# First layer's down products, first FFN call and scan inputs from whole fp32 operands

## What was changed

The down products of all four layer-0 calls take the gated hidden values and the weights as whole fp32 (`w0_down`, no split), with the hidden values as the stationary operand, 128 tokens at a time; the result has tokens on the partitions, so that the copy and the transposes at the end of a call (`end0_scalar`, `end0_tensor`) are gone. The first call's up products, its router's logits and the scans' q, forget, v and gate inputs take whole fp32 operands too (`xT_whole`, `raw0`, `wt_in_rows`). The orders of all four compute engines are written anew.

```diff
+WHOLE_NORMS = [0, 2, 3]
...
-SPLIT0 = [(0, 2), (2, 4), (4, 8), (8, 14), (14, 2 * H0), (2 * H0, 2 * H0 + 4), (2 * H0 + 4, 3 * H0)]
-SPLIT0_BY = ["vector", "vector", "gpsimd", "vector", "gpsimd", "vector", "gpsimd"]
+SPLIT0 = [(0, 2), (2, 4), (4, 8), (8, 14), (14, 2 * H0)]
+SPLIT0_BY = ["vector", "vector", "gpsimd", "vector", "gpsimd"]
+DOWN0_IN = [(0, 4), (4, H0)]
...
 TENSOR_ORDER = in_order("""
-    idle.5:0 norm.0:0 norm.1:0 idle.5:1-2 route.0:0 route.1:0 up0.0:0-1 idle.5:3-5 up0.0:2 route.0:1 idle.5:6 up0.0:3
-    spread0.0:0 up0.0:4 idle.5:7 up0.0:5-6 idle.5:8 up0.0:7 down0.0:0 up0.0:8-10 up0.1:0 route.1:1 down0.0:1-2
-    up0.1:1 spread0.1:0 up0.1:2 down0.0:3 up0.1:3-4 down0.0:4-5 up0.1:5 end0.0:0 turn.0:0 idle.5:9 up0.1:6-8
-    idle.5:10-11 turn.0:1 norm.2:0 down0.1:0 up0.1:9-10 scan.0:0-3 down0.1:1 scan.0:4-5 down0.1:2-3 scan.0:6-7
-    down0.1:4-5 scan.0:8-9 end0.1:0 scan.0:10 idle.0:0 idle.6:0 scan.0:11 norm.3:0 scan.0:12-13 scan.1:0-1 scan.0:14
...
+    idle.5:0-4 norm.0:0 idle.5:5 route.0:0 norm.1:0 up0.0:0-1 route.1:0 up0.0:2 route.0:1 up0.0:3 idle.5:6-7 up0.0:4-5
+    idle.5:8 up0.0:6-7 route.1:1 spread0.0:0 up0.0:8 turn.0:0 up0.0:9-10 down0.0:0 up0.1:0 down0.0:1-2 up0.1:1
+    down0.0:3 up0.1:2 down0.0:4-5 up0.1:3 idle.5:9 up0.1:4 idle.5:10 up0.1:5 idle.5:11 spread0.1:0 turn.0:1 up0.1:6
+    norm.2:0 down0.1:0 up0.1:7-8 scan.0:0-1 down0.1:1 scan.0:2 up0.1:9 scan.0:3-4 up0.1:10 scan.0:5 down0.1:2
+    scan.0:6-7 down0.1:3-5 scan.0:8-11 idle.0:0 norm.3:0 scan.0:12 idle.6:0 scan.0:13 scan.1:0-1 scan.0:14 scan.1:2
...
-LOW0_POOL = [(0, 2, 4), *[tuple(range(G0))] * (CALLS0 - 1)]
...
-        w0_hi = sb("w0_hi", [P, 3 * H0, P], F32R)
-        w0_lo = sb("w0_lo", [P, 3 * H0, P], F32R)
+        w0_hi = sb("w0_hi", [P, 2 * H0, P], F32R)
+        w0_lo = sb("w0_lo", [P, 2 * H0, P], F32R)
+        w0_down = sb("w0_down", [P, H0, P])
         w1_hi = sb("w1_hi", [P, 2 * H1, P], F32R)
         w1_lo = sb("w1_lo", [P, 2 * H1, P], F32R)
-        wt_hi = sb("wt_hi", [P, 4, P], F32R)
-        wt_lo = sb("wt_lo", [P, 4, P], F32R)
+        wt_in_rows = sb("wt_in_rows", [P, 4, P])
...
-            nc.scalar.activation(xT_hi[:, c, :], side(c), ACT.Copy).then_inc(norms[c]["scalar"], 1)
+            rows_ = (xT_whole if n in WHOLE_NORMS else xT_hi)[:, c, :]
+            nc.scalar.activation(rows_, side(c), ACT.Copy).then_inc(norms[c]["scalar"], 1)
...
             if k == 0:
+                if n in WHOLE_NORMS:
+                    wait_turned_hi(pe, n)
+                    for t in range(T):
+                        last = mm(side(c)[:, t * E:(t + 1) * E], xT_whole[:, c, cut(t)], wgate[:, m, :])
+                    last.then_inc(done["tensor"], 1)
+                    return
                 wait_turned(pe, n)
...
-                if step == "gate in":
-                    last = mm3(b, wt_hi[:, n, :], wt_lo[:, n, :], *z)
-                else:
-                    pe.wait_ge(wt_in[1], 16)
-                    pe.wait_ge(wt_low, 1)
+                if step != "gate in":
+                    wait_turned_hi(pe, NORM_OF_SCAN + c)
+                    pe.wait_ge(wt_in[0], 16)
                     pe.wait_ge(wt_done, len(TURN_V))
-                    last = mm3_turned(pe, NORM_OF_SCAN + c, b, wt_hi[:, n, :], wt_lo[:, n, :], *z)
+                last = mm(b, wt_in_rows[:, n, :], z)
             elif step == "v":
                 for t in range(T):
-                    last = mm3(b[:, cut(t)], z[0][:, cut(t)], z[1][:, cut(t)], wt_hi[:, 0, :], wt_lo[:, 0, :])
+                    last = mm(b[:, cut(t)], z[:, cut(t)], wt_in_rows[:, 0, :])
             elif step == "gate":
                 pe.wait_ge(s, SCAN_S["gate in"])
+                pe.wait_ge(wt_in[1], 16)
                 for t in range(T):
                     last = mm(b[:, cut(t)], gG[:, cut(t)], wt_all[:, 0, :])
...
         def up0_tensor(pe, i, t):
             n, c = H0 * i + t, norm_chunk(NORM_OF_CALL[i])
             xh, xl = xT_hi[:, c, :], xT_lo[:, c, :]
+            need(pe, f_hp, n - 1)
             if i == 0:
+                if t == 0:
+                    wait_turned_hi(pe, NORM_OF_CALL[0])
+                for k, (low, _) in enumerate(SPLIT0):
+                    if low == 2 * t:
+                        pe.wait_ge(w0_in[k], 16)
+                for k in range(2):
+                    last = mm(half_of(UP[n % 2], k), raw0[:, (2 * t + k) * P:(2 * t + k + 1) * P], xT_whole[:, c, :])
+                last.then_inc(f_up, 1)
+                return
+            if i == 1:
                 wait_w0(pe, [2 * t])
-
-            need(pe, f_hp, n - 1)
             gate = half_of(UP[n % 2], 0), w0_hi[:, 2 * t, :], w0_lo[:, 2 * t, :], xh, xl
             mm3_turned(pe, NORM_OF_CALL[i], *gate) if t == 0 else mm3(*gate)
             mm3(half_of(UP[n % 2], 1), w0_hi[:, 2 * t + 1, :], w0_lo[:, 2 * t + 1, :], xh, xl).then_inc(f_up, 1)
...
-        def down0_scalar(act, i, g):
-            G, w = G0 * i + g, width(g)
-            act.wait_ge(f_h, G + 1)
-            need(act, f_down, G + 1 - RING)
-            nc.scalar.activation(h_hi[:, G % RING, 0:w], hid[:, G % HIDS, 0:w], ACT.Copy).then_inc(f_hi, 1)
-
-        def down0_gpsimd(pool, i, k):
-            low_part0(pool, nc.gpsimd, i, LOW0_POOL[i][k], f_lo_p)
-
-        def low_part0(eng, engine, i, g, done):
-            G, w = G0 * i + g, width(g)
-
-            eng.wait_ge(f_hi, G + 1)
-            engine.tensor_tensor(h_lo[:, G % RING, 0:w], hid[:, G % HIDS, 0:w], h_hi[:, G % RING, 0:w].bitcast(F32),
-                                 ALU.subtract).then_inc(done, 1)
-
         def down0_tensor(pe, i, g):
             G = G0 * i + g
             if g == 0:
-                need(pe, f_x, i)
+                need(pe, f_x, min(i, CALLS0 - 2))
+            pe.wait_ge(f_h, G + 1)
             if i == 0:
-                wait_w0(pe, [2 * H0 + t for t in pair(g)])
-            wait_low0(pe, G)
+                for k, (low, _) in enumerate(DOWN0_IN):
+                    if low in pair(g):
+                        pe.wait_ge(down0_in[k], 16)
             for j, t in enumerate(pair(g)):
-                last = mm3(half_of(Y0, 0), w0_hi[:, 2 * H0 + t, :], w0_lo[:, 2 * H0 + t, :],
-                           half_of(h_hi[:, G % RING, :], j), half_of(h_lo[:, G % RING, :], j), t == 0, t == H0 - 1)
+                for q in range(T):
+                    last = mm(half_of(Y0[i], 0)[:, cut(q)], half_of(hid[:, G % HIDS, :], j)[:, cut(q)], w0_down[:, t, :],
+                              t == 0 and q == 0, t == H0 - 1 and q == T - 1)
             last.then_inc(f_down, 1)
 
-        def end0_scalar(act, i, _):
-            act.wait_ge(f_down, G0 * (i + 1))
-            need(act, f_turn, i)
-            nc.scalar.activation(acc[:, :], half_of(Y0, 0), ACT.Copy).then_inc(f_out, 1)
-
-        def end0_tensor(pe, i, _):
-            pe.wait_ge(f_out, i + 1)
-            for t in range(T):
-                last = nc.tensor.transpose(half_of(Y0, 1)[:, cut(t)], acc[:, cut(t)], ident)
-            last.then_inc(f_turn, 1)
-
         def end0_vector(dve, i, _):
 
             xb = chunk(norm_chunk(NORM_OF_CALL[i])).rearrange("p t d -> p (t d)")
-            dve.wait_ge(f_turn, i + 1)
-            nc.vector.scalar_tensor_tensor(out=xb, in0=half_of(Y0, 1), scalar=0.25, in1=xb,
+            dve.wait_ge(f_down, G0 * (i + 1))
+            nc.vector.scalar_tensor_tensor(out=xb, in0=half_of(Y0[i], 0), scalar=0.25, in1=xb,
                                            op0=ALU.mult, op1=ALU.add).then_inc(f_x, 1)
 
...
-                act.wait_ge(wt_in[0], 16)
-                nc.scalar.activation(flat(wt_hi, 0, 4), flat(raw_t, 0, 4), ACT.Copy).then_inc(wt_hi_done, 1)
-            elif k == 1:
                 act.wait_ge(wt_ps, 1)
-                nc.scalar.activation(out_whole[:, 0:P], SCAN[1][:, 3 * P:4 * P], ACT.Copy).then_inc(wt_hi_done, 1)
-                nc.scalar.activation(flat(raw_t, 6, 9), SCAN[1][:, 0:3 * P], ACT.Copy).then_inc(wt_hi_done, 1)
+                nc.scalar.activation(out_whole[:, 0:P], SCAN[1][:, 3 * P:4 * P], ACT.Copy).then_inc(wt_turned, 1)
+                nc.scalar.activation(flat(raw_t, 6, 9), SCAN[1][:, 0:3 * P], ACT.Copy).then_inc(wt_turned, 1)
...
         def turn_gpsimd(pool, _, k):
-            if k == 0:
-                pool.wait_ge(const_in, 16)
-                nc.gpsimd.tensor_scalar(centre[:, :], ident, -1.0 / P, None, ALU.add).then_inc(centre_done, 1)
-            else:
-                pool.wait_ge(wt_hi_done, 1)
-                nc.gpsimd.tensor_tensor(flat(wt_lo, 0, 4), flat(raw_t, 0, 4), flat(wt_hi, 0, 4).bitcast(F32),
-                                        ALU.subtract).then_inc(wt_low, 1)
+            pool.wait_ge(const_in, 16)
+            nc.gpsimd.tensor_scalar(centre[:, :], ident, -1.0 / P, None, ALU.add).then_inc(centre_done, 1)
...
             for k, (low, high) in enumerate(SPLIT0):
                 sp.dma_start(raw0[:, low * P:high * P], a["w0"][:, low * P:high * P]).then_inc(w0_in[k], 16)
```

(75 more changed lines are left out.)

87 lines of the change are left out of this document (25 added, 62 removed).

## The program it belongs to

```python
def _L0_ffn_ref(x, w_gate, w_g, w_u, w_d):          # 8 experts, 176 hidden, top 2
    scores = x @ w_gate
    topk_scores, topk_idx = jax.lax.top_k(scores, K)
    topk_probs = jax.nn.softmax(topk_scores, axis=-1)
    gating = jnp.sum(jax.nn.one_hot(topk_idx, E, dtype=topk_probs.dtype) * topk_probs[..., None], axis=-2)
    hidden = jax.nn.silu(jnp.einsum('bsd,edm->ebsm', x, w_g)) * jnp.einsum('bsd,edm->ebsm', x, w_u)
    expert_out = jnp.einsum('ebsm,emd->ebsd', hidden, w_d)
    return jnp.einsum('bse,ebsd->bsd', gating, expert_out)

x = L0_attn_x
x = x + 0.5 * _L0_ffn_ref(_layernorm(x), ...)       # layer 0, calls 0 and 1
x = x + _L0_attn_ref(_layernorm(x), ...)            # gated linear attention (the scans)
x = x + 0.5 * _L0_ffn_ref(_layernorm(x), ...)       # layer 0, calls 2 and 3
x = x + 0.5 * _L1_ffn_ref(_layernorm(x), ...)       # 8 experts, 512 hidden, top 2
x = x + _L1_attn_ref(_layernorm(x), ...)            # spiking attention
x = x + 0.5 * _L1_ffn_ref(_layernorm(x), ...)
```

## Where the time went without the edit

| what | before |
|---|---|
| time, median of 3 (us) | 199.54 (199.52 to 199.62) |
| profiled execution, its own time (us) | 201.3 |
| its span, slowest core (core 5) (us) | 199.5 |
| spans of the other cores (us) | 196.9 to 199.3 |
| mean granted TensorE clock, cores 0 to 3 / 4 to 7 | 0.998 / 0.985 |
| busy share PE / DVE / ACT / POOL | 95% / 81% / 56% / 53% |

### Its profile

One profiled execution on the slowest core, in us unless ns is written; L12 is line 12 of the kernel. 1 busy time (PEld: TensorE's weight loads), 2 busy tenths in 40 slices (PEclk: granted clock), 3 DMA queues, 4 the chain that ended last, 5 costly groups with the idle time before them and its releaser, 6 DMA issues.

```text
span 199.5 us, 4445 instructions; the slowest of 8 cores (196.9 to 199.5 us)
## 1 busy us (share of the span) xinstructions
PE 189.2 (95%) x1536; PEld 175.6 (88%) x1536; DVE 162.3 (81%) x469; ACT 112.0 (56%) x298; POOL 106.6 (53%) x117
## 2 busy tenths in 40 slices
PE   7798899999999999999999999999988999999992
PEld 5678898898898998999999999998986768999991
DVE  2879969689899879869579999989889865798872
ACT  2288775761641564666665665766853331776550
POOL 5258799546312893988964598336630501254320
PEclk9999999999999999999999999999999999998889
DMA  5899535010220243000000000000000000000000
GB/s 112 183 314 328 188 81 132 2 53 3 53 54 5 57 107 102 0 2 3 0 2 3 0 0 5 0 0 3 0 0 2 3 2 3 0 0 3 0 0 26
DMA packets 5383, 9.14 MB, mean 46 GB/s; under 512 B 754, under 2 KB 2162, under 8 KB 5362
## 3 DMA queue, kind: packets, MB, share of 16 engines
q1 hardware_dynamic: 5074, 8.77, 16.1%
q10 hardware_dynamic: 288, 0.10, 0.2%
HBM read 8.73 MB, written 0.13 MB: 44 GB/s over the span
## 4 chain that ended last, share of the span: by engine, by line
PE 78%; DVE 9%; DMA 4%; issue 3%; POOL 2%; ACT 2%; SPq 1%; DVEq 0%
PE bank L412 73%; DMA gw<-in_w 4%; PE bank L1330 3%; DVE hid L1152 2%; DVE hid L1182 1%; DVE stats L502 1%; DVE spk L971 1%; POOL rstd L461 1%; DVE x L1342 1%; PE bank L560 1%; POOL w_lo L1390 1%; POOL arstd L938 1%; ACT gw L927 0%; DVE x_own L1342 0%; DVE mom L455 0%
## 5 line engine op out<-in xcount | busy, mean ns | idle before, releaser
L412 PE MATMUL bank<-xT_hi,w_hi 128*128 128x256 f32 x184 | 55.7, 303 | 2.1 <-DVE hid L1152 1.7
L412 PE MATMUL bank<-xT_lo,w_hi 128*128 128x256 f32 x184 | 52.0, 283 | 0.0
L412 PE MATMUL bank<-xT_hi,w_lo 128*128 128x256 f32 x184 | 52.0, 282 | 0.0
L1273 ACT ACTIVATE hid<-bank,cols 128x256 f32<-128x256 f32 x96 | 39.1, 475 | 16.8 <-PE bank L412 16.6
L1295 POOL TENSOR_TENSOR h_lo<-hid,h_hi 128x512 fp32r<-128x512 f32 x21 | 27.9, 1327 | 33.3 <-DVE h_hi L1285 33.3
L412 PE MATMUL bank<-h_hi,w_hi 128*128 128x256 f32 x140 | 41.4, 296 | 0.0
L412 PE MATMUL bank<-h_lo,w_hi 128*128 128x256 f32 x140 | 39.9, 285 | 0.0
L412 PE MATMUL bank<-h_hi,w_lo 128*128 128x256 f32 x140 | 39.8, 284 | 0.0
L412 PEld LDWEIGHTS bank<-xT_hi,w_hi 128*128 128x128 f32 x184 | 35.1, 191 | 4.5 <-DVE hid L1152 2.9
L412 PEld LDWEIGHTS bank<-xT_hi,w_lo 128*128 128x128 f32 x184 | 35.2, 191 | 0.3
L412 PEld LDWEIGHTS bank<-xT_lo,w_hi 128*128 128x128 f32 x184 | 35.1, 191 | 0.0
(11 more groups left out here) (186 smaller groups left out, 327.7 us busy)
## 6 DMA issues: line engine op xcount, KB each, us to landing
raw<-in_w SPq DMA_DIRECT2D x16, 256.0 KB, 2.7
rows<-in_rows SPq DMA_DIRECT2D x1, 772.5 KB, 10.9
gw<-in_w SPq DMA_DIRECT2D x2, 256.0 KB, 8.0
...
```

The source lines that it names most:

```text
L412: return nc.tensor.matmul(dst, lhsT, rhs, start=start, stop=stop)
L1273: nc.scalar.activation(half_of(hid[:, G % HIDS, :], k), half_of(UP[G % 2], k), ACT.Silu, bias=cols[:, t:t + 1]).then_inc(m_silu, 1)
```

## On the chip

The edit saved 1.6% of the run time.

| what | before | after |
|---|---|---|
| time, median (us) | 199.58 (199.52 to 200.31, 4 runs) | 196.89 (196.66 to 196.91, 4 runs) |
| profiled execution, its own time (us) | 201.3 | 196.9 |
| its span, slowest core (us) | 199.5 (core 5) | 195.1 (core 3) |
| spans, undisturbed cores (us) | 196.9 to 198.2 (cores 0 to 3) | 193.8 to 195.0 (all but core 3) |
| busy share PE / DVE / ACT / POOL | 95% / 81% / 56% / 53% | 97% / 79% / 50% / 41% |

The change made the kernel faster: ratio 0.9843, 95% interval 0.9813 to 0.9874. In the profiled execution of before, cores 4 to 7 had a granted clock of 0.81 for 15 us of the last call and ended some 1.5 us late for it.

A forecast was written before the change was run, and what follows sets the result against it. The prediction took TensorE, nearly all its matmuls from 12 us on, to bound the kernel. Adding 6.1 us of products and removing 5.3 us gave +0.8 us, so 200.3 us, range 198.3 to 202.2.

The forecast's parts named there:

- dearer products on TensorE: Down tiles and first-call up products from whole fp32 operands: 4.2 us and 1.9 us more, 6.1 us added in all.
- products, fillers and waits that go: Removed: transposes 0.9, router 0.2, fillers 1.1, earlier first product 0.8, gating waits 1.7, call ends 0.6; together 5.3 us.
- ScalarE and GpSimd lose some 40 us of splitting, but neither sets the end: Whole kernel: some 40 us of splitting leaves these two engines, with no gain counted for it.
- The price of the products: On TensorE: 450 ns per down tile against 355, 4.2 us; 440 ns per first-call up product against 355, 1.9 us.
- The eight transposes: On TensorE: eight transposes removed at about 110 ns each, 0.9 us.
- the first router: On TensorE: some of the first router's products go, 0.2 us.
- the scan inputs: Scans' input products: dearer by columns, but v products go from twelve short to four whole ones; about cancel.
- the 1.7 us of waits on VectorE's gating: TensorE's 1.7 us of waits on VectorE's gating should be covered by slower products and a lighter VectorE.
- 1.1 us of fillers: First call: nine fillers under GpSimd's split move to where TensorE waits anyway, gaining 1.1 us.
- 0.8 us of an earlier start: First call: first product earlier than 9.23 us, where it stands behind both routers, gaining 0.8 us.
- the 4.2 that was forecast for them together: Gains of 1.7 us gating waits, 1.1 fillers, 0.8 earlier first product and perhaps 0.6 from copy and transposes leaving call-end chains.

## Afterwards

### Why the prediction was wrong

The prediction said 200.3 us, 0.8 us slower, with a range of 198.3 to 202.2; the kernel took 196.89 us, faster by 2.7. Its sum was +6.1 us of dearer products on TensorE against 5.3 us of products, fillers and waits that go, all of it credited to the operands.

**The main cause of the outcome.** The whole operands by themselves do not pay: the same change in the old instruction orders took 204.7 us, its down products alone 204.0, its first-call part with the scans' inputs alone 200.5, against 199.9 for the kernel before, run beside them. What pays is that the four orders were made anew around operands that take the split work off ScalarE (112 to 97 us busy), GpSimd (107 to 80) and VectorE (162 to 154, each on the slowest core): TensorE's waiting from the first transposes to the input norm of the last call fell from 7.9 to 2.8 us on core 0, against about 2.8 us of net added work apart from fillers. In the old orders, with the same operands, it was 9.2 us. With the split work of the hidden values put back into the changed kernel as dead work, which no product waits for, it took 235.6 us. So it is shown that the operands need the new orders, and that these orders, as they stand, do not bear the split work. That the freed time on the side engines is what made the orders possible is the likely reading, but argued in part: the dead steps also wait in order and hold buffers, and some 7 us of what they cost is a granted clock of 0.5 behind TensorE's waits. Whether another order could have reached this with split operands was not tried, and which moved step ended which wait is not shown.

**"ScalarE and GpSimd lose some 40 us of splitting, but neither sets the end": the step that failed.** The two lost 42 us, as said, and both were off the chain of waits, so their time was priced at nothing, and the new orders had no term in the sum. But each engine works in order, and GpSimd's split of hidden values stood between the splits of the second layer's weights. In the kernel before, 25 of the 32 pieces of the weight split were done by 75 us, ahead of the hidden splits of calls 2 and 3; in the changed kernel 16 of them run from 76 to 91 us, at the end of call 2 and in call 3. What the runs showed in place of the nothing: the operands in the old orders cost 4.8 us, and the orders then bring back 7.8. From the input norm of call 3 on (78 us), the time to that of the last call fell from 88.1 to 87.7 us on core 0, and its waiting from 4.5 to 2.4, although the down products there cost 1.4 us more and only 0.4 us of transposes went.

**The price of the products: too high by 1.8 us.** A record of 128 columns was taken at 112 ns from a group of four, whose last gap is longer; in long runs it is 105 to 106 ns. Down products added 2.8 us, not 4.2, and the first call's up products 1.5, not 1.9: 4.3 in place of 6.1. The form of the price, two records per product, four for a down tile, held. The eight transposes (0.9 us) and the first router (0.2) came out as said, and the scan inputs, which were to cancel, cost 0.4 less. In number these 2.2 us are the larger part of the 3.4 between forecast and measurement; with them alone the sum would have given some 198.1 us, and 1.2 us would still be missing.

**The waits of the first call.** It was said that the 1.7 us of waits on VectorE's gating would be covered and that 1.1 us of fillers and 0.8 us of an earlier start would be gained. The waits fell further: from the first transposes to the input norm of call 2 waiting went from 3.5 to 0.4 us. The operands do this in part only: with the first call's operands and the scans' inputs alone, in the old orders, the waiting stayed at 3.0 us and the kernel was slower by 0.27%; with all the whole operands in the old orders it was 2.0 us. The first product came at 7.8 to 9.3 us over the eight cores against 8.6 to 9.9 before, 0.5 us earlier in the mean but 0.7 us later on core 0. Summed up on core 0, waits, fillers and start brought 4.4 us (5.1 and 1.3 less 1.95), close to the 4.2 that was forecast for them together; as the operands in the old orders raised the waiting, that closeness is luck. On core 1 they brought 7 us.

**The fillers.** They were said to move to where TensorE waits anyway. Ahead of the first transposes TensorE waited 0.67 us on core 0, and the twelve added fillers took longer than that: the first transposes came at 7.7 instead of 5.7 us there. So of the 3.8 us gained behind this point, some was given back in front of it (1.95 us on core 0, next to nothing on core 1). With the twelve left out, core 2, at full granted clock, ended about 0.8 us earlier over four executions, but the time was 197.3 us; in the profiled execution six other cores had a granted clock of 0.81 for 7 to 15 us.

**Expected of the old orders.** My first explanation on seeing the traces, that the operands pay whatever the order, was wrong by 6 us or more. It missed that a buffer of the gated hidden values is now held until its down product is through: in the old orders VectorE stood 1.02 us for such a product, and TensorE 0.58 us behind it. Eight buffers in place of six took the kernel in the old orders from 204.7 to 202.9 us.
